# Attention recurrence of two head pairs in one stretch of 64x64 matmuls

### What does this kernel compute?

```python
x = x + 0.5 * ffn(layernorm(x))
x = x + attn(layernorm(x))
x = x + 0.5 * ffn(layernorm(x))

def ffn(x):
    x_prev = x shifted by one token, zeros first
    xr = mu_r * x + (1 - mu_r) * x_prev
    xk = mu_k * x + (1 - mu_k) * x_prev
    return sigmoid(xr @ W_r) * (square(relu(xk @ W_k)) @ W_v)

def attn(x):                       # 16 heads of 64
    q, k, v = x @ Wq.T, x @ Wk.T, x @ Wv.T
    a = sigmoid(x @ Wg.T)
    for t:                         # per head, h is 64 x 64
        h = a_t[:, None] * h + k_t[:, None] * v_t[None, :]
        y_t = q_t @ h
    return layernorm(y) @ Wo.T
```

### What was edited?

Attention runs in 64 iterations `M` of two head pairs. Two gate tiles, two extra tiles, q and k of the first pair, q and k of the second and two more extra tiles go to fixed pairs of PSUM banks (`PT`, `PX`, `PH`, `PY`), and then `block_of(M)` does the recurrence of both pairs: the inner parts of stretch M-2, the scores of stretch M, the products of M-1 and the parts from the state of M-2. Scores, products, y and states now fill 512 columns where they filled 256. In iterations 1 to 6 (`g_ahead`), which have two extra tiles and not four, the two gate tiles stand ahead of the preceding stretch and not behind it. The two matmuls of the layernorm statistics, which stood ahead of q and behind the recurrence, both stand behind the first k tile. The mask, the four state operations of VectorE and the y evacuations of ScalarE take both pairs at once. The last y group's statistics come from added-up tiles, as the other groups' do, and not from one pair of matmuls per tile. At the end of attention four output tiles stand between the last stretches.

```diff
-def extras(N):
-    a, j = N // NJ, N % NJ
-    if a == 0:
-        return [("V", z) for z in ((), (2, 3), (4,), (5,), (6,), (7,), (), ())[j]]
-    if j < 4:
-        return [("V", NJ * a + 2 * j), ("V", NJ * a + 2 * j + 1)]
-    if a >= 1:
-        return [("O", NJ * (a - 1) + 2 * (j - 4)), ("O", NJ * (a - 1) + 2 * (j - 4) + 1)]
-    return []
...
+def extras(M):
+    a, s = M // 4, M % 4
+    def v(*n):
+        return [("V", NJ * a + m) for m in n]
+    def o(g, *n):
+        return [("O", NJ * g + m) if g >= 0 else None for m in n]
+    if M < 6:
+        return v(2 * s, 2 * s + 1) + [None, None]
+    if s == 0:
+        return o(a - 2, 4, 5) + v(0, 1)
+    if s == 1:
+        return v(2, 3) + o(a - 2, 6, 7)
+    return v(4, 5, 6, 7) if s == 2 else o(a - 1, 0, 1, 2, 3)
+def g_ahead(M):
+    return 1 <= M <= 6
...
-    PB = [P[0], P[1], P[2], P[7]]
-    PX = P[3:5]
-    PY = P[5:7]
+    PT, PX, PH, PY = P[0:2], P[2:4], P[4:6], P[6:8]
...
+            def masked(M, h):
+                if M == 0:
+                    e.wait_ge(evF[2 + h], FU1 // 6)
...
+            def scores(M):
+                for r in range(2):
+                    N = 2 * M + r
+                    qn, kn = q[N % 6], k_[N % 2]
+                    for b in range(4):
+                        for hh in range(2):
+                            for c in range(2):
+                                t0, s0 = 128 * b + 64 * c, 256 * r + 64 * b
+                                h = slice(64 * hh, 64 * hh + 64)
+                                i = mm(PX[hh][64 * c:64 * c + 64, s0:s0 + 64], kn[h, t0:t0 + 64],
+                                       qn[h, t0:t0 + 64], start=(r == b == 0), stop=(b == 3),
+                                       tile_position=(64 * hh, 64 * c))
+                i.then_inc(t_s, 1)
...
+            def block_waits(M):
+                if M < NM:
+                    e.wait_ge(v_q, 2 * M + 2)
+                    e.wait_ge(v_k, 2 * M + 2)
+                    if norm_at(M):
+                        of, i = norm_at(M)
+                        e.wait_ge(v_var, (ly if of == "y" else lx)(i) + 1)
+                    elif extras(M)[0]:
+                        evacuated(extras(M)[0])
...
+                if M >= 2:
+                    e.wait_ge(v_hp1, M - 1)
+                    e.wait_ge(v_st, M - 1)
+                if 1 <= M <= NM:
+                    if (M - 1) % 2 == 0:
+                        e.wait_ge(a_vt, 4 * ((M - 1) // 2) + 4)
+                    for N in (2 * M - 2, 2 * M - 1):
+                        e.wait_ge(s_kt[N % 4], 16 * (N // 4 + 1))
...
+            def block_of(M):
+                block_waits(M)
+                if M >= 2:
+                    intra(M - 2)
+                if M < NM:
+                    scores(M)
+                if 1 <= M <= NM:
+                    products(M - 1)
+                if M >= 2:
+                    from_state(M - 2)
...
-            proj("G", 0, "wg", t_g)
-            v_tile(0)
-            v_tile(1)
-            for N in range(NN):
-                ln = norm_at(N)
+            for M in range(NM):
+                ln = norm_at(M)
+                if not g_ahead(M):
+                    g_tile(M, 0)
+                    g_tile(M, 1)
+                extra(M, 0)
+                extra(M, 1)
+                q_tile(M, 0)
+                k_tile(M, 0)
                 if ln:
-                    mean_of_sums(*ln, N)
-                proj("Q", N, "wq", t_q)
-                proj("K", N, "wk", t_kk)
-                if N >= 1:
-                    block_of(N)
-                if ln:
-                    mean_of_squares(*ln, N)
-                if N + 1 < NN:
-                    proj("G", N + 1, "wg", t_g)
-                for kind, z in extras(N):
-                    if kind == "V":
-                        v_tile(z)
-                    else:
-                        o_tile(z)
+                    mean_of_sums(*ln, M)
+                    mean_of_squares(*ln, M)
+                q_tile(M, 1)
+                k_tile(M, 1)
+                extra(M, 2)
+                extra(M, 3)
+                if g_ahead(M + 1):
+                    g_tile(M + 1, 0)
+                    g_tile(M + 1, 1)
+                block_of(M)
             i = F2
-            block_of(NN)
+            for h in range(2):
+                evacuated(extras(NM - 1)[2 + h])
+                o_tile(PT[h], NN - NJ - 4 + h)
+            block_of(NM)
+            e.wait_ge(v_st, NM)
+            for h in range(2):
+                o_tile(PX[h], NN - NJ - 2 + h)
+            block_of(NM + 1)
...
+            def mask_s(M):
+                e.wait_ge(t_s, M + 1)
+                if M >= 2:
+                    e.wait_ge(t_yi, M - 1)
+                out = st[M % 2][:].rearrange("p (h r t) -> p h r t", h=2, r=8)
+                e.tensor_tensor(out, PXv.rearrange("p h (r t) -> p h r t", r=8),
+                                mask[:].unsqueeze(1).unsqueeze(1).to_broadcast([128, 2, 8, HC]),
                                 ALU.mult).then_inc(v_st, 1)
...
+            for M in range(NM):
+                a, s = M // 4, M % 4
+                last, ln = a == NG - 1, norm_at(M)
+                if M >= 1:
+                    o_extra(M - 1, 2)
+                    o_extra(M - 1, 3)
+                    mask_s(M - 1)
+                if M >= 2:
+                    state_first(M - 2)
+                    state_between(M - 2)
+                scan(2 * M)
+                if M >= 2:
+                    state_second(M - 2)
+                    update_h(M - 2)
+                if M >= 3:
+                    y_sums(M - 3)
...
```

More of the change, by code:

```diff
@@ L188, in build_program @@
     o = FW + 16 * KB
[L189 to L198, removed]
+    hp = at("hp", 2 * TW, BF16, o)
+    q = [at(f"q{s}", TW, BF16, o + KB * (2 + s)) for s in range(6)]
+    k_ = [at(f"k{s}", TW, BF16, o + KB * (8 + s)) for s in range(2)]
+    kT = [at(f"kT{s}", TW, BF16, o + KB * (10 + s)) for s in range(4)]
+    st = [at(f"st{s}", 2 * TW, BF16, o + KB * (14 + 2 * s)) for s in range(2)]
+    ep = at("ep", TW, BF16, o + 18 * KB)
+    em = at("em", TW, BF16, o + 19 * KB)
+    la = at("la", TW, F32, o + 20 * KB)
+    lam = at("lam", TW, F32, o + 22 * KB)
+    xa = ([at(f"xa{s}", TW, F32, o + (24 + 2 * s) * KB) for s in range(4)]
           + [at(f"xa{4 + s}", TW, F32, o + 2 * s * KB) for s in range(4)])
@@ L288, in build_program @@
     evF = [sem(f"ffn_bank_evacuated_{b}") for b in range(6)]
-    evA = [sem(f"attn_bank_evacuated_{b}") for b in range(4)]
+    a_g, a_vt = sem("g_evacuated"), sem("v_evacuated")
+    v_q, v_k, v_o = sem("q_scaled"), sem("k_scaled"), sem("o_added")
     t_stat, t_fb1, t_fb2 = sem("stat_rows"), sem("mean_bcast"), sem("rstd_bcast")
@@ L310, in build_program @@
     v_hp0, v_hmid, v_hp1, v_h = sem("hp_first"), sem("h_between"), sem("hp_second"), sem("h_ready")
[L311 removed]
     v_xs, v_xq, v_ya, v_yq = sem("x_sums"), sem("x_square_sums"), sem("y_sums"), sem("y_square_sums")
     t_sq = sem("mm_square_sums")
[L314 removed]
+    s_kt = [sem(f"kT_landed_{s}") for s in range(4)]
     mur1 = lambda j: vecs[:, 32 + j:33 + j]
@@ L479, in gpsimd @@
             for a in range(NG):
+                for kind, z in [t for t in extras(4 * a)[0:2] if t]:
+                    if kind == "O":
+                        turn(z)
                 xbload(A0 + a + 2)
[L481 to L487, removed]
+                for kind, z in [t for t in extras(4 * a + 1)[2:4] + extras(4 * a + 3) if t]:
+                    if kind == "O":
+                        turn(z)
+            for z in range(NN - NJ - 4, NN - NJ):
+                turn(z)
+            xaload(NN - 5)
             for z in range(NN - 4, NN):
@@ L749, in proj, with g_tile, q_tile, k_tile @@
                 n.then_inc(signal, 1)
-            def v_tile(z):
+            def g_tile(M, h):
+                N = 2 * M + h
+                if N % NJ == 0:
+                    e.wait_ge(v_app, 4 * (A0 + M // 4) + 4)
+                if M == 0:
+                    e.wait_ge(evF[h], FU1 // 6)
+                elif extras(M - 1)[2 + h]:
+                    evacuated(extras(M - 1)[2 + h])
+                else:
+                    e.wait_ge(a_g, N - 1)
+                proj(PT[h], N, "wg", t_g)
+            def q_tile(M, h):
+                if h == 0:
+                    if M == 0:
+                        e.wait_ge(evF[4], FU1 // 6)
+                    elif M >= 2:
+                        e.wait_ge(v_hmid, M - 1)
+                elif M == 0:
+                    e.wait_ge(v_var, lx(A0) + 1)
+                elif M >= 3:
+                    e.wait_ge(a_y, M - 2)
+                proj((PH if h == 0 else PY)[0], 2 * M + h, "wq", t_q)
+            def k_tile(M, h):
+                if h == 0:
+                    if M == 0:
+                        e.wait_ge(evF[5], FU1 // 6)
+                    elif M >= 2 and (M - 2) // 4 < NG - 1:
+                        e.wait_ge(v_h, M - 1)
+                elif M == 0:
```

(208 more changed lines are left out.)

539 lines of the change are left out of this document (167 added, 372 removed).

### Where does the old version spend its time?

How to read it: one execution, slowest core, us unless ns; L and a number is a source line. 1 busy time by engine, 2 the same in 40 slices (tenths; PEclk the granted TensorE clock), 3 DMA queues, 4 the chain that set the end, 5 groups by cost and what they waited for, 6 DMA issues and landing times.

```text
span 2597.0 us, 57949 instructions; the slowest of 8 cores (2593.9 to 2597.4 us)
## 1 busy us (share of the span) xinstructions
PE 2578.0 (99%) x19712; PEld 1192.8 (46%) x19712; DVE 2124.8 (82%) x3535; ACT 1333.1 (51%) x2636; POOL 220.9 (9%) x373
## 2 busy tenths in 40 slices
PE   8999999999999999999999999999999999999999
PEld 3444444444444444444444444444444444444444
DVE  7888888888788888887888878788888888888885
ACT  4544444444465666655566556666543444444441
POOL 1000000000001111111111111111120000000000
PEclk9999999999999999999999999999999999999999
DMA  9757886674524333434333343433474544544442
GB/s 168 174 114 196 172 184 152 157 170 107 160 40 93 75 76 82 93 81 97 81 77 78 85 97 79 97 77 81 108 209 127 133 131 113 146 98 146 113 131 98
DMA packets 215951, 304.73 MB, mean 117 GB/s; under 512 B 77920, under 2 KB 126064, under 8 KB 214640
## 3 DMA queue, kind: packets, MB, share of 16 engines
q0 software_dynamic: 77216, 133.23, 26.0%
q1 hardware_dynamic: 138448, 167.80, 22.7%
HBM read 241.22 MB, written 109.05 MB: 135 GB/s over the span
## 4 chain that ended last, share of the span: by engine, by line
PE 95%; DVE 2%; issue 1%; DMA 1%; ACT 1%; DVEq 0%; SPq 0%; ACTq 0%; POOLq 0%
PE P L500 95%; DMA s_xb<-x 0%; DVE s_tr L1319 0%; DMA s_xres<-x 0%; DVE s_xk L1299 0%; DMA s_kT<-s_k 0%; DVE s_lam L1482 0%; DVE s_d L1291 0%; DVE s_U L1285 0%; DVE s_xres L1330 0%; DVE s_xsq L1262 0%; ACT s_kr L1016 0%; DVE s_xs L1250 0%; DVE s_xb L1273 0%; ACT s_xsq L944 0%
## 5 line engine op out<-in xcount | busy, mean ns | idle before, releaser
L500 PE MATMUL P<-s_xk,s_W_wkf 128*128 128x512 bf16 x2048 | 453.1, 379 | 2.6 <-DVE s_xk L1299 2.3
L500 PE MATMUL P<-s_xr,s_W_wr 128*128 128x512 bf16 x2048 | 447.9, 379 | 0.1
L500 PE MATMUL P<-s_kact,s_W_wvf 128*128 128x512 bf16 x2048 | 447.2, 379 | 0.0
L500 PEld LDWEIGHTS P<-s_kact,s_W_wvf 128*128 128x128 bf16 x2048 | 200.4, 98 | 241.3
L500 PEld LDWEIGHTS P<-s_xr,s_W_wr 128*128 128x128 bf16 x2048 | 200.3, 98 | 241.4 <-issue 0.8
L500 PEld LDWEIGHTS P<-s_xk,s_W_wkf 128*128 128x128 bf16 x2048 | 199.6, 98 | 239.7 <-issue 5.3
L1319 DVE SCALAR_TENSOR_TENSOR s_tr<-P,s_s 128x512 bf16<-128x512 f32 x256 | 167.7, 686 | 125.3 <-PE P L500 123.5
L1016 ACT ACTIVATE s_kr<-P 128x512 bf16<-128x512 f32 x256 | 148.7, 595 | 224.0 <-PE P L500 118.6
L1023 ACT ACTIVATE s_s<-P 128x512 bf16<-128x512 f32 x256 | 148.4, 597 | 197.3 <-PE P L500 196.9
L500 PE MATMUL P<-s_xn,s_W_wg 128*128 128x512 bf16 x1024 | 242.6, 380 | 0.4
L500 PE MATMUL P<-s_xn,s_W_wk 128*128 128x512 bf16 x1024 | 241.9, 379 | 0.0
(11 more groups left out here) (134 smaller groups left out, 3325.5 us busy)
## 6 DMA issues: line engine op xcount, KB each, us to landing
s_xres<-x SPq DMA_DIRECT2D x62, 1024.0 KB, 7.8
s_xb<-x POOLq DMA_DIRECT2D x94, 512.0 KB, 8.6
x<-s_xres SPq DMA_DIRECT2D x32, 1024.0 KB, 5.9
s_xa<-x POOLq DMA_DIRECT2D x128, 256.0 KB, 3.8
x<-s_xa POOLq DMA_DIRECT2D x128, 256.0 KB, 2.6
o<-s_xres SPq DMA_DIRECT2D x30, 1024.0 KB, 5.0
s_xres<-x SPq DMA_DIRECT2D x4, 512.0 KB, 7.3
s_W_wkf<-wkf POOLq DMA_DIRECT2D x4, 512.0 KB, 12.4
```

The source lines that it names most:

```text
L500: return e.matmul(*args, skip_group_check=True, **kw)
```

### What were the times without the change?

| | before |
|---|---|
| median of 3 runs | 2600.43 us |
| lowest run | 2600.33 us |
| profiled execution | 2599.82 us |
| its span (slowest core) | 2597.0 us |
| TensorE busy | 2578.0 us, 99% |
| TensorE weight loads busy | 1192.8 us, 46% |
| VectorE busy | 2124.8 us, 82% |
| ScalarE busy | 1333.1 us, 51% |
| GpSimd busy | 220.9 us, 9% |
| chain that ended last | 95% TensorE matmuls |

### What was predicted before the run?

TensorE was taken as the bound; 20 us saved on handovers, 4 added for mask waits, 4 added and 2 given back at attention's end sum to -14 us, so 2586 us, range 2574 to 2602 us.

### What happened to the run time?

The edit cost 0.86% of the run time.

| | before | after |
|---|---|---|
| median (of 6 runs each) | 2600.23 us | 2622.06 us |
| ratio of the undisturbed runs | | 1.0086, 95% interval 1.0075 to 1.0097 |
| profiled execution | 2599.82 us | 2621.42 us |
| its span (slowest core) | 2597.0 us | 2619.9 us |
| TensorE busy | 2578.0 us | 2569.9 us |

The change made the kernel 0.9% slower, 22 us, though each of the three engines has less to do. In some runs of most kernels one die or both ran at a lower clock; the ratios leave these out.

What follows compares the result with a forecast made beforehand.

Steps and rivals of the forecast that it cites:

- The larger work stays and TensorE is the bound: Attention stage: large projections and 64x64 matmuls all stay; TensorE, busy 151 of 154 us, sets the end.
- One change between 128x128 and 64x64 matmuls costs 0.26 us, 64 are saved, 17 us, perhaps 5 more: Recurrence of each head pair: 0.26 of its 0.79 us is handover; two pairs in one stretch save one in two.
- What is added, waits for VectorE alone: Attention: the added costs were mask waits, 4 us, and the end's waits on VectorE, 4 us less 2.
- Waits for the mask where gate tiles stand ahead of the stretch, 4 us: Iterations with gate tiles ahead: a V tile needs the bank the mask frees; 5 x about 0.8 us.
- End of attention, 4 us less 2: Last two stretches wait about 4 us for VectorE's masks and state updates; shorter statistics of the last y return 2.
- VectorE keeps up elsewhere: Rest of attention: wider state updates take about 1.2 us off VectorE per two pairs, so it should stay off the path.
- The rival that the prediction gave most weight: Stretches with y centring and norms: masks and scalings 1 us late in half of 64 iterations, 32 us lost; no chance given.

### Why was the prediction wrong?

The forecast was 2586 us, 14 us faster, with 2602 us as the upper end of its range; the kernel took 2622 us, 22 us slower. **The main cause is late code on TensorE:** two head pairs in one stretch are 256 instructions of 64x64 matmuls in 1.1 us, a whole 16 KB block of code, and on each core some 19 to 24 of the 64 stretches stood still until the next block had come, 22 to 27 us in all. With the stretches moved clear of the block boundaries, by 4694 waits that have nothing to wait for between the large matmuls, the kernel took 2600.4 us. With such waits in lumps it took 2710 us when they put the stretches onto the boundaries and 2627 us when they put them clear, 83 us apart, of which the 166 more waits of the first make at most some 10.

Late code is not the whole miss. With it all but gone the kernel was no faster than the one before (1.0003, 0.9993 to 1.0013), where the forecast was 14 us less: what merging the stretches saved was lost again at the end of attention and to waits for the mask, and in that run in part to the extra waits.

- *The larger work stays and TensorE is the bound:* right, it is busy for 98% of the span.
- *One change between 128x128 and 64x64 matmuls costs 0.26 us, 64 are saved, 17 us, perhaps 5 more:* right in kind, too high in size. Four undisturbed iterations take 18.60 + 19.03 + 18.60 + 19.07 = 75.30 us, the eight that they replace took 76.23, so the gain is 0.23 us for each of the 64 iterations, 15 us and not 20. On the cause of the handover, the Trainium skill, page "TensorEngine Tiling (Array Packing)", section "Key Properties", says that a change of tiling mode drains TensorE. The trace agrees so far: the last large matmul and the first small one start 0.31 us apart where large ones are 0.216 apart, and the last small one and the next large one 0.12 where small ones are 0.01 apart; together that is 0.2 us more for each stretch.
- *What is added, waits for VectorE alone:* the step that failed. The sum put the supply of TensorE's own instructions at nothing, and it cost 22 to 27 us on each core. The kernel before gave no sign of it, since a stretch of half a block can't use up a whole block; but the numbers for a bound were in its profile: 165 transfers of 16 KB for some 42400 instructions, and 64 matmuls with their weight loads in 0.53 us, thus 256 instructions in about 1.1 us.
- *Waits for the mask where gate tiles stand ahead of the stretch, 4 us:* right, four waits of up to 1.5 us, 4.8 us on each of the six cores whose records are complete. Two more were hidden behind stalls on code and came up, of 1.0 us each, when the stalls were gone.
- *End of attention, 4 us less 2:* mis-sized. From the last scores to the last group's output tiles it took 51.7 us (1908.23 to 1959.92) where the kernel before took 34.6 (1902.36 to 1936.99); four more output tiles are 6.9 us of that, and the shorter statistics gave back 0.6 (0.4 us of matmuls in place of 1.0), so 11 us were lost. In it are one stall on code of 1.8 us, a wait of 4.2 us for a state, and some 3 us by which two groups of 16 large matmuls took longer than the 3.6 us of the full clock. The state was late because VectorE stood 3.7 us for the DMA of an x tile, which the forecast had not looked at:

```profile
1911.14 5.31 PE L493 MATMUL P<-s_yraw,s_W_wo 128*128 128x512 bf16 x16
...
1917.29 3.63 PE L493 MATMUL P<-s_yraw,s_W_wo 128*128 128x512 bf16 x16
...
1920.42 0.75 DVE L1626 SCALAR_TENSOR_TENSOR s_xa<-P,s_wob,s_xa 128x512 f32<-128x512 f32 x1 [3.74 <-DMA s_xa<-x]
...
1925.13 0.50 PE L493 MATMUL P<-s_st,s_V 64*64 64x64 bf16 x32 [4.21 <-DVE s_hp L1578]
...
1926.26 4.86 PE L493 MATMUL P<-s_xk,s_W_wkf 128*128 128x512 bf16 x16
```

- *VectorE keeps up elsewhere:* right. With the code stalls gone the iterations in the middle kept 18.60 to 19.09 us. What the wider state updates save was put at 1.2 us for two pairs, twice what its own durations give: four operations, each of 0.69 us in place of two of 0.42, are 0.6 us, and the trace has 3.4 us before and 2.7 after. The rival that the prediction gave most weight, late masks and scalings in half of the iterations, named a time near the measured one (2615 us) by a mechanism that isn't there; that the number was near is chance.

Put together for one core, first gate tile to the last group's output tiles: 15 us saved by the merge, 27 lost to late code, 5 to the mask and 9 more at the end make 26 us longer; measured are 1263.9 - 1239.4 = 24.5 us. Two tries at the end of attention, both of which only changed the order of VectorE's work around the late x tile, gained nothing. So the end's part is argued from the trace and not shown by a run: none made the DMA of the x tile start earlier.

### What carries over to other kernels?

Count instructions as well as microseconds: a burst of small matmuls that uses up a 256-instruction block faster than the next one comes (here 0.9 to 2.3 us of transfer and 1.2 to 1.6 us more) stalls wherever a block boundary falls badly, and "issue" idle in the midst of one group of matmuls is its sign. Half a block per burst was free and a whole block was not, so put large matmuls between the halves, or move the burst by its place in the code. Satisfied waits that do this cost nothing that shows when about one stands between two large matmuls, 1.5 us in an iteration with two in every gap, and 1.1 to 1.5 us for each 24 or more in a row. Where a wait goes and the time stays, look for what else stood behind the same late transfer.

### What did the runs show of the hardware that was not expected?

- A stall that ends on a code block's boundary, 1.2 to 1.6 us after its transfer ended, in each of some 490 cases over the kernels: late code has one form, wherever it falls.
- The same code with the same places of its boundaries ran with 56 such stalls on one core and with one on another, in one execution; the transfer began 2 to 6 us ahead of the stretch on the one and at a median of 0.4 us ahead on the other.
- The granted clock after such a wait: in the 20 us from 1910 the mean granted clock was 0.83, one third of the time at 1.2 GHz, behind stalls of 1.8 and 4.2 us, and 16 output matmuls took 5.31 us and not 3.63. After most stalls of 1.1 to 1.5 us it stayed at 2.4 GHz.

```profile
1910.00:1930.00 20.00, 14.80 (x199) 6.85 (x200) 14.30 (x21) 6.71 (x10) 4.35 (x9) 0.83 0.70 220
```
